# The end of the first layer with more columns in the stream and shared sums, and the attention loop begun behind the transposed probabilities

### Which function is being tuned?

```python
def _L0_conv_ref(x, weight_real, weight_imag):        # x: 8 x 32 x 128 x 128
    multiplier = symmetric_padding(complex(weight_real, weight_imag), ...)
    x_ft = symmetric_padding(rfftshift(rfft2(x, norm='forward')), ...)
    out_ft = einsum('bixy,ioxy->boxy', x_ft, multiplier)
    return irfft2(irfftshift(out_ft), s=(128, 128), norm='forward')

def _L1_conv_ref(x, ...):                             # 32 tokens t, 32 heads n
    xn = inorm(x.reshape(B * T, 1, H, W))
    k, q, v = (fno_layer(xn, ...) for each)           # spectral conv + 1x1 skip
    scores = einsum('bntk,bnsk->bnts', qf, kf) / sqrt(Hs * Ws)
    p_attn = softmax(scores, axis=-1)
    av = einsum('bnts,bnsk->bntk', p_attn, vf)
    p = fno_layer(av, Pcw, Psw, H, W)
    a = inorm(p + xa);  an = inorm(a)
    m = fno_layer(an, m0, inner_norm=True, act=True)
    m = fno_layer(m, m1, inner_norm=True)
    return inorm(m) + a

x = x + _L0_conv_ref(_gn(x), ...)                     # _gn: group norm, 32 groups of 4 channels
x = x + _L1_conv_ref(_gn(x), ...)
```

### Which lines change?

At the end of layer 0:

- mixed is laid out anew, so that images t and t + 16 stand side by side for each kx.
- columns and rows_back of the first half are made from step 35 of the stream on, not 46; then quarter_columns makes 16 more kx inside the stream (steps 51 and 57), each call for 16 images, and the last 16 (and kx of j = 64) behind it. back_quarters holds the matrices along x with zero rows for the other image of a pair.
- The last pick is split by sets. The sums of the images are made before the last part is added (sum_parts), and the last part's share comes from the sums of half through the same matrices (sum_half and eight products of four columns). Squares are made by ScalarE for six quads and by bn_stats on VectorE for two.
- The filler products (keep_clock) move behind the third x1_ready, three instead of two, and one instead of two behind the group sums.

In layer 1:

- All three blocks are one.
- BEFORE_PROBS is 14, not 18: the heads 14 to 17 move into the loop, which now starts with attend(0) as soon as the probabilities are transposed; the mixing sums and the constant are made beside it.
- by_mode(m), turned(m) and the filter of group m stand in step m, not m + 1; the pixel products are in steps 0 to 3. Behind the last attend come by_mode and turned of the last group alone.
- GpSimd makes tables up to 24, not 26, behind the stream, and the other nine behind vec_wide.

```diff
-CLOCK1, CLOCK2, CLOCK4 = 2, 2, 2
+CLOCK1, CLOCK2, CLOCK4 = 3, 1, 2
-EARLY_TABLES, BEHIND_MIX, SHARED_FROM, BEFORE_PROBS = 18, 26, 13, 18
+EARLY_TABLES, BEHIND_MIX, BEFORE_PROBS = 18, 24, 14
-TWO_BANKS, COLUMNS_AT = 44, (46, 50, 54, 58)
+TWO_BANKS, COLUMNS_AT, SUMS_AT = 33, (35, 39, 43, 47, 51, 57), (57, 58, 59, 61)
+PAIR_UNITS, KX = 4, 16
+QUAD_AT = (0, 1, 4, 5, 2, 3, 6, 7)
+SQUARED_QUADS = 6
...
+        def quarter_columns(bank, u, h, ks, sets):
+            for b in sets:
+                rhs = K("back_y")[:, b * 2 * N:(b + 1) * 2 * N]
+                for k in ks:
+                    for e in range(2):
+                        for c in range(2):
+                            at, first, pair = 64 * e + 32 * c, 32 + KX * h + c, NIM * (2 * u + e) + k
+                            last = nc.tensor.matmul(image(bank, k)[at:at + 32, :], dv[:, b, pair, first:first + KX, :].rearrange("p j i -> p (j i)"),
+                                                    rhs[:, c * N:(c + 1) * N], start=(b == 0 and k == 0), stop=(b == SETS - 1 and k == NIM - 1), tile_position=(0, at))
+            return last
+        def quarter_rows(bank, halves, m, h):
+            e, second = m % 2, m // 2 % 2
+            rows = slice(64 * e, 64 * e + 64)
+            return nc.tensor.matmul(bank, image(back_quarters, 2 * h + second)[rows, :], halves[rows, :], start=True, stop=True, tile_position=(64 * e, 0))
...
-                pe.wait_ge(part_added, QUADS)
-                keep_clock(ps[2], CLOCK1)
-                pe.wait_ge(mixer_in, 16)
-                pe.wait_ge(picked, NF)
+                def images_back(m):
+                    pe.wait_ge(half_sb, m // 4 + 1)
+                    if m >= 6:
+                        pe.wait_ge(x1_ready, m - 5)
+                    quarter_rows(ps[2 + m % 6], half[m // 4], m, 1).then_inc(img_ps, 1)
+                pe.wait_ge(part_added, 2 * QUADS)
                 pe.wait_ge(d_ready, NF)
-                for p in range(QUADS // 2 + 1):
-                    if p < QUADS // 2:
-                        if p >= 2:
-                            pe.wait_ge(half_sb, p - 1)
-                        columns(pe, ps[p % 2], p, 1).then_inc(col_ps, 1)
-                    if p >= 1:
-                        pair_back(p - 1)
+                quarter_columns(ps[0], 0, 1, range(NIM), (0,))
+                pe.wait_ge(picked, NF + 1)
+                pe.wait_ge(d_ready, NF + 1)
+                quarter_columns(ps[0], 0, 1, range(NIM), (1,)).then_inc(col_ps, 1)
+                quarter_columns(ps[1], 1, 1, range(2), range(SETS))
+                images_back(0)
+                images_back(1)
+                quarter_columns(ps[1], 1, 1, range(2, NIM), range(SETS)).then_inc(col_ps, 1)
+                for m in range(2, QUADS):
+                    images_back(m)
+                for m in range(QUADS):
+                    pe.wait_ge(summed2, m // 4 + 1)
+                    last = quarter_rows(ps[m % 2][:, NIM * QUAD_AT[m]:NIM * QUAD_AT[m] + NIM], half_sums[:, m // 4 * NIM:m // 4 * NIM + NIM], m, 1)
+                last.then_inc(img_ps, 1)
+                pe.wait_ge(x1_ready, 3)
+                keep_clock(ps[4], CLOCK1)
...
-                for m in range(QUADS):
-                    add_x(m)
-                    if m >= 1:
-                        sum_x(m - 1)
-                sum_x(QUADS - 1)
+                for m in range(len(SUMS_AT), QUADS - 1):
+                    sum_parts(QUAD_AT[m])
+                link(sum_parts(QUAD_AT[QUADS - 1]))
+                sum_half(0)
+                add_x(0)
+                add_x(1)
+                sum_half(1)
+                for m in range(2, QUADS):
+                    add_x(m)
+                by_half = moments[:, :].rearrange("w (t h c) -> w t h c", h=2, c=3)
+                for m in range(SQUARED_QUADS, QUADS):
+                    ...
+                        last = nc.vector.bn_stats(moments[:, 6 * i:6 * i + 6], image(xs, NIM * QUAD_AT[m] + k))
...
             def late_heads(m):
-                return range(BEFORE_PROBS + 2 * m + (m > 0), min(BEFORE_PROBS + 2 * m + 3, MF))
+                return range(BEFORE_PROBS + min(3 * m, 2 * m + 5), BEFORE_PROBS + min(3 * m + 3, 2 * m + 7))
...
-        with nc.Block() as block:
...
-                pe.wait_ge(gt_in, 64)
-                pixels(0)
+                def first_step(fs):
+                    pe.wait_ge(shifted, 2)
+                    attend(0)
+                    heads(pe, fs[0])
+                    pe.wait_ge(vec_wide, 1)
+                    nc.tensor.matmul(const_bank, wide[0:32, 0:P], mix_one[0:32, :], start=True, stop=True).then_inc(const_ps, 1)
+                    pe.wait_ge(mix_ready, 1)
+                    pe.wait_ge(gt_in, 64)
+                    pe.wait_ge(h_act, BEFORE_PROBS)
+                    pixels(0)
+                    heads(pe, fs[1])
+                    by_mode(0)
+                    heads(pe, fs[2])
+                    first_column()
                 for m in range(LAST):
                     fs = late_heads(m)
+                    if m == 0:
+                        first_step(fs)
+                        continue
                     attend(m)
...
                     heads(pe, fs[0])
-                    if m == 2:
-                        pe.wait_ge(zero_done, 2)
-                    if m >= 1:
-                        by_mode(m - 1)
-                    if m < 3:
-                        pixels(m + 1)
-                    for f in fs[1:]:
-                        heads(pe, f)
-                    if m >= 1:
-                        turned(m - 1)
+                    if m < 4:
+                        pixels(m)
+                        heads(pe, fs[1])
+                        if m == 2:
+                            pe.wait_ge(zero_done, 2)
+                        by_mode(m)
+                        heads(pe, fs[2])
+                        turned(m)
+                    else:
+                        by_mode(m)
+                        heads(pe, fs[1])
+                        turned(m)
+                        for f in fs[2:]:
+                            heads(pe, f)
                 attend(LAST)
                 attend_last()
-                by_mode(LAST - 1)
                 by_mode(LAST)
-                turned(LAST - 1)
                 turned(LAST)
```

More of the change, by code:

```diff
@@ L481, in mix @@
                             pe.wait_ge(w_in[arrival(j + b)[0]], 16 * arrival(j + b)[1])
+                            if b == 1:
+                                last.then_inc(mix_ps, 1)
+                                pe.wait_ge(picked, j - 2)
+                                bank = ps[4 + (j + 1) % 4]
                         for q in range(Q):
@@ L569, in _ @@
                     copy_spectra(j)
+                    if j == VP_AT:
+                        act.wait_ge(mixer_in, 16)
+                        for k, (name, which) in enumerate((("back_x1", "even"), ("back_x1", "odd"), ("back_x2", "even"), ("back_x2", "odd"))):
+                            last = nc.scalar.activation(image(back_quarters, k), K(name), ACT.Copy, scale=K(which))
+                        last.then_inc(part_half, 1)
                     if j - 2 in COLUMNS_AT:
@@ L590, in _ @@
                 half_of(1)
[L591 to L596, removed]
+                for m in range(SQUARED_QUADS):
                     square(m)
@@ new lines, in build, with unit, heads @@
+            FG = (MF + 3) // 4
+            turned_u = keep("turned_u", FG * P)
+            tu_ps, tu_sb, h_ps, h_act, h_dve, p_ps = (sem("s2_" + n) for n in ("tu_ps", "tu_sb", "h_ps", "h_act", "h_dve", "p_ps"))
+            def unit(f, half):
+                return (2 * f + half) % 3 if f < BEFORE_PROBS else half
+            def heads(pe, f):
+                pe.wait_ge(diag_ready, f + 1)
+                for half in range(2):
+                    u = 2 * f + half - (3 if f < BEFORE_PROBS else 2)
+                    if u >= 0:
+                        pe.wait_ge((h_act, h_dve)[u % 2], u // 2 + 1)
+                    if 2 * f + half == 2 * BEFORE_PROBS:
+                        pe.wait_ge(h_dve, BEFORE_PROBS)
+                    for k, r in enumerate((2 * half, 2 * half + 1)):
+                        for q in range(Q):
+                            last = nc.tensor.matmul(ps[2 * unit(f, half) + k][32 * q:32 * q + 32, 0:256], XU3[32 * r:32 * r + 32, f, :],
+                                                    table_of(f)[32 * r:32 * r + 32, 256 * q:256 * q + 256], start=True, stop=True, tile_position=(32 * r, 32 * q))
+                    last.then_inc(h_ps, 1)
@@ L1208, in inverse_columns @@
-        def inverse_columns(m):
-            return nc.tensor.matmul(ps[2 + m % 2], K("inv_w"), half4[m % 2], start=True, stop=True)
-        result = [quad(result4, k) for k in range(4)]
-        chain5_in, var5, root5, c5_ready, inv5_ps, half5_sb, out5_ps, skip_ready, with_skip_ready, finished = (
```

(47 more changed lines are left out.)

500 lines of the change are left out of this document (248 added, 252 removed).

### Where does the old version spend its time?

One profiled execution on the slowest core, in us unless ns is written; L12 is line 12 of the kernel. 1 busy time (PEld: TensorE's weight loads), 2 busy tenths in 40 slices (PEclk: granted clock), 3 DMA queues, 4 the chain that ended last, 5 costly groups with the idle time before them and its releaser, 6 DMA issues. The chain is left out here.

```text
span 437.1 us, 11050 instructions; the slowest of 8 cores (429.5 to 437.1 us)
## 1 busy us (share of the span) xinstructions
PE 322.9 (74%) x4670; PEld 202.2 (46%) x4670; DVE 304.3 (70%) x644; ACT 161.9 (37%) x500; POOL 74.0 (17%) x43
## 2 busy tenths in 40 slices
PE   1588664547455657868779598989899977989776
PEld 0564332314232324534426385433666664766544
DVE  2679578616699885566654877974255768898877
ACT  3763111102111112212206625673555321756855
POOL 1000000000000008993039000001900000200003
PEclk9999889958999899899989799995699985999899
DMA  8999999999999999999950030380213400000005
GB/s 233 340 334 328 347 341 341 331 332 344 341 335 348 343 343 340 331 328 340 331 169 3 10 136 1 108 138 3 97 51 101 124 25 0 3 0 1 0 4 190
DMA packets 22273, 85.43 MB, mean 195 GB/s; under 512 B 1680, under 2 KB 10000, under 8 KB 13904
## 3 DMA queue, kind: packets, MB, share of 16 engines
q1 hardware_dynamic: 21136, 80.18, 55.4%
q10 hardware_dynamic: 1088, 4.54, 3.0%
HBM read 78.43 MB, written 6.29 MB: 194 GB/s over the span
## 5 line engine op out<-in xcount | busy, mean ns | idle before, releaser
L485 PE MATMUL banks<-bulk 128*32 128x256 f32 x1040 | 75.6, 409 | 68.5 <-issue 36.8
L292 POOL TENSOR_TENSOR bulk<-coef,cst 128x1024 f32<-128x1024 f32 x33 | 64.7, 1997 | 251.4 <-DVE coef L726 163.5
L556 ACT COPY bulk<-banks 64x128 f32<-64x128 f32 x130 | 35.2, 271 | 148.5 <-PE banks L466 147.8
L619 DVE TENSOR_TENSOR twin<-banks,cst 128x512 f32<-128x512 f32 x65 | 44.9, 691 | 56.9 <-PE banks L485 56.2
L485 PEld LDWEIGHTS banks<-bulk 128*32 128x32 f32 x1040 | 32.3, 113 | 95.4 <-issue 47.4
L622 DVE TENSOR_REDUCE mixed<-twin 128x64 f32<-128x512 f32 x65 | 67.4, 1036 | 2.2
L466 PE MATMUL banks<-cst,bulk 128*64 128x128 f32 x520 | 46.3, 302 | 0.9 <-DVE bulk L346 0.9
L466 PEld LDWEIGHTS banks<-cst,bulk 128*64 128x64 f32 x520 | 29.6, 145 | 30.0 <-issue 25.6
L822 PE MATMUL banks<-bulk 32*32 32x256 f32 x1056 | 34.9, 451 | 6.2 <-issue 3.3
L829 ACT COPY bulk<-banks 128x512 f32<-128x512 f32 x46 | 25.7, 590 | 25.2 <-PE banks L822 24.7
L829 DVE COPY bulk<-banks 128x512 f32<-128x512 f32 x20 | 13.8, 691 | 16.4 <-PE banks L822 16.4
(11 more groups left out here) (335 smaller groups left out, 496.4 us busy)
## 6 DMA issues: line engine op xcount, KB each, us to landing
bulk<-in_w SPq DMA_DIRECT2D x64, 1024.0 KB, 14.5
xs<-in_x SPq DMA_DIRECT2D x4, 512.0 KB, 8.4
g_d<-mixed ACTq DMA_DIRECT2D x4, 512.0 KB, 3.2
mixed<-g_d SPq DMA_DIRECT2D x4, 512.0 KB, 7.8
mix_d<-twin SPq DMA_DIRECT2D x8, 256.0 KB, 2.1
mixed<-mix_d SPq DMA_DIRECT2D x4, 512.0 KB, 4.8
out<-bulk SPq DMA_DIRECT2D x8, 256.0 KB, 2.1
bulk<-in_weights ACTq DMA_DIRECT2D x1, 1120.0 KB, 12.3
```

The source lines that it names most:

```text
L292: return nc.gpsimd.tensor_tensor(table_of(f).rearrange("p (m k) -> p m k", k=KQ), coef[:, f * 2 * NH:(f + 1) * 2 * NH].unsqueeze(2).broadc ...
L485: last = nc.tensor.matmul(bank[32 * q:32 * q + 32, b * KY * T:(b + 1) * KY * T], operands[:, at:at + 4 * KY], weights_of(j)[:, k * KY * T: ...
L556: last = nc.scalar.copy(x_tiles[rows, j % XTILES, :, f, :], spec_bank(j)[rows, 0:2 * PAIRS].rearrange("p (m a) -> p m a", a=2))
L619: tt(t.rearrange("p (s k o) -> p s k o", s=SETS, k=KY), ps[4 + j % 4].rearrange("p (s k o) -> p s k o", s=SETS, k=KY), K("own_ky").unsquee ...
```

### What were the times without the change?

| | us |
|---|---|
| time, median of 3 runs | 439.25 (437.89 to 439.38) |
| profiled execution, its time | 439.27 |
| its span (slowest core, core 3) | 437.1 |
| spans of the 8 cores | 429.5 to 437.1 |
| busy: PE, DVE, ACT, POOL | 322.9, 304.3, 161.9, 74.0 |
| mean granted clock of the cores | 0.906 to 0.930 |
| last weights of layer 0 in use (last L485 of mix) | 224.78 to 225.44 |
| totals for layer 1's group norm begin (L977) | 245.54 |
| probabilities transposed (L1064) | 292.09 to 292.54 |
| first pixel products of the third block (L1293) | 304.06 |

### What was predicted before the run?

It took DMA to bound the first layer's stream, then DVE and ACT to set that layer's end. From 439.25 us it subtracted 6.2 there and 4.8 in attention: 428.2 us, 8 times in 10 between 421.5 and 434.5.

### What happened to the run time?

Run time went up by 0.9%.

The changed kernel takes 441.0 us, median of 20 runs (439.68 to 445.88). The kernel before, run on the same chips in turn with it, takes 437.19 us (20 runs, 434.44 to 440.44). The ratio is 1.009, with a 95% interval of 1.0069 to 1.0112: the change makes the kernel 0.9% slower. The profiled execution took 440.68 us; its cores have spans of 433.1 to 438.8 us at granted clocks of 0.921 to 0.937, not lower than before (0.906 to 0.930).

The account below looks back on a forecast made before the run.

Parts of the forecast that it names:

- The stream: Layer 0 until the last weights land: waits for DMA, about twelve added operations of 0.7 us fit, end unchanged.
- The end of the first layer: Behind the stream in layer 0: DVE and ACT set the end, totals begin near 239.3 us, 6.2 us gained.
- The attention loop: Attention part of layer 1: net gain of 4.8 us after subtracting 3 us for by_mode and turned.
- less waiting: Attention part: first attend directly behind the probabilities puts heads' copies and mixing chain behind products, 3 us gained.
- an earlier full clock: Attention part: PE, at 0.50 of its clock from about 295 us, reaches full clock sooner, 2 us gained.
- fewer groups behind the last attend: Loop's end: one group's products and filter, not two, follow the last attend, 2 us gained.
- no block boundaries: Layer 1: two block boundaries go, 0.8 us gained.
- products that wait for copies of their own step: Attention loop: by_mode and turned now wait for copies made in the same step, 3 us lost.
- The strongest way to the other side: Stream, layer 1 transforms and seven loop steps: 14 us lost, 442.2 us; chance of slower 0.04.

### Why was the prediction wrong?

The prediction was 428.2 us with 0.92 for faster. Measured were 441.0 us against 437.19, ratio 1.009 [1.0069, 1.0112]. Step by step:

**The stream. Right.** It said that the added sums and adds fit behind the DMA and the stream ends where it did. The last reduce of the picks began at 227.58 us in the median over eight cores, 227.18 before, and ended at 228.21, 228.22 before.

**The end of the first layer. Right in mechanism, too large in size.** It put the totals of the group norm 6.2 us earlier. They came 5.2 us earlier (240.19 against 245.36); it had the split pick end 0.7 us earlier than the old one, and it ended level. At the first products of the mode stage 3.3 us were left of that, 3.7 counted from the last pick. The 1.5 to 2 us between lie in the transforms of the second layer. TensorE's granted clock was at or near half in both kernels there (0.50 to 0.69 from 245 to 250 us on the cores of the changed kernel, 0.50 to 0.64 before), so why these transforms take longer stays open.

**The attention loop. Wrong, and here the prediction failed.** It summed 4.8 us of gain: less waiting and an earlier full clock, fewer groups behind the last attend, no block boundaries, minus 3 us for products that wait for copies of their own step. Measured from the transposed probabilities to the inverse transform behind the loop, the stretch grew from 71.1 to 79.2 us. What failed is the term that stood against the gains: 3 us for those waits alone. It put at nothing what GpSimd's tables do to VectorE, and it did not ask whether the stop of TensorE ahead of the half clock would stay as it was. With the nine late tables not made and the transfer behind that stop moved away, the same stretch took 66.3 us, 12.9 less, and the kernel 430.92 us, 0.9776 [0.97, 0.9852] of the kernel before. That the stretch is then 4.7 us shorter than the 71.0 of the kernel before on that chip, close to the forecast 4.8, does not show that the gains were summed rightly: the kernel before has the stop too and was not run without it. With the tables alone away the stretch was 1.2 us shorter than before (69.8 against 71.0). The 3 us themselves were not measured.

*The main cause: GpSimd's tables hold VectorE.* The change starts the attention early, so the operations of the filter that work only within SBUF (the copy of the constant part, the weighted products, the squares) fall into the 17.8 us in which GpSimd makes nine tables. Before, the first of them began 2 us after GpSimd was done, on the slowest core. Each now waits for the end of a GpSimd instruction and takes 1.65 to 2.05 us on the slowest core instead of 0.17 to 0.29; operations with an operand in PSUM in the same stretch take 0.28 and 0.29. Five of them in one chain keep VectorE from the copy that frees TensorE's bank. TensorE stands 5.85 us there (4.9 to 5.9 on the eight cores) and then runs at a granted clock of 0.50, its attend at 3.44 us instead of 1.95. With the nine late tables not made and all else as changed, the stretch took 69.8 us instead of 79.2 and the kernel 0.9947 [0.9894, 1.0001] of the kernel before. Starting the tables at the transposed probabilities instead gained only 2.2 us of the stretch: the filter was nearly free, and two operations of the mixing chain took 1.97 and 2.01 us in its place.

*The second cost: the stop of TensorE near 290 us.* In the middle of a run of products TensorE issues nothing for 2.47 us (median over cores; 0.9 before), with no semaphore to wait for, while DMA engines move the normalized images back in (share 1.2 until then), and it comes out of it at a granted clock of 0.50. With the last quarter of these images stored about 20 us earlier, there is no stop near 290 on any core; it follows the transfer to 272 to 276 us, with 0.7 to 2.65 us. The stretch behind the probabilities took 73.6 us instead of 79.2, and the kernel was as fast as the kernel before, 1.0003 [0.9959, 1.0048]. A longer stop is not the new loop's doing. With the new end of the first layer (and nine late tables), and the old loop, it was 2.94 us, and that kernel gained nothing, 1.0042 [0.9998, 1.0086], though its first layer held its 3 us. The prediction had seen the half clock from 295 us on and booked 2 us of gain from leaving it sooner. It did leave it sooner: from 300 to 305 us the clock was 0.50 on all eight cores before and is full now. The second stop, behind the held VectorE, takes this back (0.59 to 0.67 from 310 to 320). That the transfer which reads the images back causes the first stop is shown by moving it. By what way, the traces suggest: TensorE goes on 1.2 to 1.8 us after a packet of the DMA queue named instruction has ended, and such packets come late while the DMA engines are full (on the slowest core none began between 281.8 and 291.9 us, at a share of 1.0 to 1.2, where 4 to 5 us lie between them just before). So it seems to wait for instructions that come in behind the transfer; this was not tried. Why the stop is longer in the changed kernel stays open, and so does how much of the 5.6 us the kernel before would gain too.

**The strongest way to the other side** was given as 442.2 us: last picks held back by 3 us (they were not), 4 us of half clock in the transforms (they took 1.5 to 2 us longer, at a clock that was half in both kernels), and 1 us of stalls in each of seven steps for products that wait for their own copies. The time came close to it by another road. The stall is one of 5.65 us in one step, not seven of one, and its cause is not the order of TensorE's work but a neighbour of VectorE. That the number was near is luck.

The moved stop has its price. In the two kernels that store the last quarter of the images early, the stretch from the products to the transposed probabilities took 27.0 to 27.4 us instead of 24.5 on seven of sixteen cores, those on which the stop near 275 us is longer than 2 us.

### What carries over to other kernels?

Before work is moved in time, list what the other engines do in the stretch where it will land. If GpSimd works from SBUF there, price every VectorE copy, product or sum that has no PSUM operand at up to one whole GpSimd instruction more, and find the bank or buffer that its chain releases. Where the clock is at half in a stretch that you count on, find the stop that made it fall. A stage that ends earlier can still meet the same transfer, and lose there what it had gained; and a transfer that is moved can take its stop along.

### What did the runs show of the hardware that was not expected?

- A VectorE COPY of 128x32 in fp32 took 1.95 us beside a GpSimd TENSOR_TENSOR of 2.00 us, against 0.17 without it. On the slowest core five different operations took 1.65 to 2.05 us whatever their size, and each ended 0.04 to 0.15 us behind the end of a GpSimd instruction. On another core one that was issued near the end of a GpSimd instruction took only 0.44 us. GpSimd hardly slowed: one instruction began 1.96 us behind the last without held operations and up to 2.02 beside them.
- VectorE's reduction of 128x256 beside the same kind of GpSimd instruction at the end of the first layer took 0.63 us (0.59 without it), though it has no operand in PSUM, and its additions of 128x512 from PSUM 0.61 us each (six in 3.67): neither is held.
- TensorE's stop near 290 us, 0.6 to 4.4 us long, begins and ends inside one run of products with no semaphore between them. It was there on nearly every core while the DMA share was near 1.2 just ahead of it. When the transfer lay about 20 us earlier, the stop lay near 275 us on fourteen of sixteen cores.
- All 56 such stops of 0.6 us or more in the eight traces end 1.2 to 1.8 us behind the end of a packet of 16 KB of the DMA queue named instruction.
- Behind either stop the granted clock was 0.50 and stayed there for 5 to 8 us although TensorE was busy (5.00 of 5 us at 0.52 from 295 to 300, 4.00 of 4 at 0.54 from 320 to 324), so a stop of 4 to 6 us cost more than its length.
